# Spreading the last stage of a graph-and-feed-forward kernel over three groups

## The chip, the cores and the metric

The program runs on one core of one Trainium2 chip. The metric is its device time in microseconds (us), the median of several runs; lower is better. TensorE (PE in the rows) multiplies matrices, VectorE (DVE), ScalarE (ACT) and GpSimd (POOL) work on elements, SyncE (SP) issues transfers. Each engine runs its own list of instructions in order; the engines meet only at semaphores.

## The reference

64 tiles `x` of 128 nodes by 128 features, with an adjacency matrix each, go through two layers of a graph step and a feed-forward step. Every step has the form `x += f(layernorm(x))`. The first three steps are not touched by the change. The last one is, per token row `y` of a layer-normalised tile:

```python
t   = max_d (y[d] + Wt[f, d])            # for each of 512 features f: a max-plus product, plus bt
z   = max over 8 convex lines(t) mixed with max over 8 concave lines(t)      # piecewise linear in t
g   = sigmoid(y @ Wg + bg);  e = gelu(y @ Wc + bc)
out = (g * z + (1 - g) * e) @ Wd + bd;   x = x + out
```

## The kernel before

The stages run one after the other, each in a block of its own. The last one works in groups of `G4 = 4` tiles; there are `NG = 16` groups.

The max-plus product is not computed over all 128 columns `d`. For each token the largest 8 values of `y + mwrow` are found (`select`: MAX8, FIND_INDEX8, MATCH_REPLACE8, a cast of the indices in `hand_index`, and a further MAX8 for the largest value left over). A **batch** of 8 **candidates** is then evaluated for a tile: TensorE turns the indices into PSUM bank `BM` (`turn_onehots`, 8 transposes), ScalarE makes one-hot columns from them (`onehots`: Abs, then Relu, each on 128x1024), TensorE picks the rows of the transposed `Wt`, three bfloat16 matmuls for each candidate (L1275), into one of four PSUM banks `PS[u % 4]`. The first candidate of a batch is copied into the tile's accumulator `T[j]` by ScalarE (`first`, L1372), the other seven are folded in by VectorE (`maximum`, L1519). So each candidate is a **unit** `u`, and TensorE is at most four units ahead of VectorE (`cand_used`).

A token is **open** when the smallest value of its row of `T` is below what a value left over could still give. The open tokens of the four tiles are packed into one tile of **slots**: their numbers come from a small matmul (`F_SLOT`), VectorE makes selection matrices `slotm` (L1564), TensorE gathers the rows into `BM` (`F_ROWS`, L1304), ScalarE copies them to `YO` (L1443), TensorE transposes the selection matrices (`F_SLOTT`), ScalarE copies those to `slotT` (L1445), and then two more batches (16 candidates) are evaluated for the slots into `TO`. Four **merge** matmuls (L1326) scatter `TO` back and VectorE folds them into the four `T[j]`. Then TensorE transposes each `T[j]` into `BZ[j]` (L1339) and ScalarE copies it to `Zall` (L1463).

The **functions** of a group, four chunks `c` of 128 features: ScalarE evaluates six lines and hinges (L1408, L1410), GpSimd adds the first two (`pair`, L1200), VectorE adds the other four one at a time (`step`, L1532), TensorE computes two projections (L1245), ScalarE Tanh, Gelu and a scaling (L1419 to L1424), GpSimd combines them (`close`: L1207, L1210, L1213, three passes in a chain), TensorE multiplies by `Wd` into `BOUT` (L1147; `bdrow` first, L1143, in float32), VectorE adds `x` (`finish`).

Nothing plans this at run time: each engine's order is written out by hand. In `iteration(g)` all engines handle the four tile batches of group `g`, then the slots of the same group `g`, its merges and its transposes; the functions of group `g - 1` are put between them. TensorE's places for these are the tables `GATE_AFTER`, `GELU_AFTER` and `OUT_AFTER`, by unit number; VectorE's are `STEP_AFTER`. ScalarE's order is that of `iteration` in its block: six lines, three functions, then the one-hots of the next tile. The stage is 16 iterations and then a tail with the functions of group 15. SyncE stores each group when `out_made` allows it.

The single buffers that tie the parts together are `T` (one set of four accumulators), `YE` (candidates' values), `BM`, and `OHT` (two).

Of the kernel before, what the change touches and what calls it, by code (L numbers as in the profile page):

```python
# [13 lines left out]
P = 128  # L14
NT = 64
E = 8
NC = 4
# [31 lines left out]
def build(nc, a, out):  # L49
    with ExitStack() as ctx:  # L50
# [37 lines left out]
        bdrow = sb("bdrow", [1, G4 * P])  # L88
# [36 lines left out]
        class Carve:  # L125
# [4 lines left out]
            def __call__(self, n):  # L130
# [14 lines left out]
        b3, b3sum = carve(4 * P)[0:3, :], carve(4 * P)[0:3, :]  # L145
        b3p = [carve(2 * P).bitcast(BF16)[0:3, :] for _ in range(3)]
# [17 lines left out]
        loads += [(bdrow[:, j * P:(j + 1) * P], a["L1_ffn_bd"].rearrange("(o d) -> o d", o=1)) for j in range(G4)]  # L164
        loads += [(b3[i:i + 1, (1 + j) * P:(2 + j) * P], a[n].rearrange("(o d) -> o d", o=1) if j == 0 else a[n])
                  for i in range(3) for j, n in enumerate(["L0_gnn_bias", "L1_gnn_b_loop", "L1_gnn_bg_loop"])]
# [50 lines left out]
        with nc.Block() as block:  # L217
# [71 lines left out]
            def _(dve):  # L289
# [50 lines left out]
                for i in range(2):  # L340
                    link(dve.scalar_tensor_tensor(brows[:, :, 2 * i * P:2 * (i + 1) * P],
                                                  b3p[2].rearrange("p (w d) -> p w d", w=2), third[:, 2:3],
                                                  b3sum.rearrange("p (w d) -> p w d", w=2), ALU.mult, ALU.add))
# [760 lines left out]
        carve = Carve()  # L1104
        Zall = carve_ex(NC * GW)
        Z = [Zall[:, c * GW:(c + 1) * GW] for c in range(NC)]
        T = [carve_ex(NH) for _ in range(G4)]
        ring = [carve_ex(GW) for _ in range(8)] + [carve(GW) for _ in range(4)]
        TO = carve(NH)
        YE = carve(G4 * YW).rearrange("p (j w) -> p j w", j=G4)  # L1110
# [3 lines left out]
        xna, xT4 = [carve(GW) for _ in range(2)], carve(GW)  # L1114
# [7 lines left out]
        top = [carve(8) for _ in range(G4)]  # L1122
        topo = carve(R2)
        rest = carve(8 * G4)
        resto = carve(8)
        taken = carve(2)
# [39 lines left out]

        ENTRIES, STEPS = HINGES + 1, HINGES - 1

        GATE_AFTER, GELU_AFTER = [2, 10, 18, 38], [3, 11, 19, 40]
        OPEN_KNOWN, ROWS_TURNED = 30.5, 31.5  # L1170
        OUT_AFTER, LAST_OUT_AFTER = [24, 36, 46], 9
# [3 lines left out]
        BZ = [BFN[0], BFN[1], BM, BFN[0]]  # L1175
        with nc.Block() as block:
# [10 lines left out]
            def _(pool):  # L1187
                def candidates_of(g):

                    pool.wait_ge(xna_ready, g + 1)  # L1190
                    if g >= 1:
                        pool.wait_ge(bm_filled, (g - 1) * FILLS + F_ROWS + 1)
                    pool.tensor_tensor(YE[:, :, 0:P], per_tile(xna[g % 2]),
                                       mwrow[:, :].unsqueeze(1).to_broadcast([P, G4, P]), ALU.add).then_inc(y_made, 1)

                def pair(m, c):
# [5 lines left out]
                def close(m, c):  # L1202
# [13 lines left out]
                for g in range(NG + 1):  # L1216
                    m0 = (g - 1) * NC
                    if g >= 1:
                        pair(m0, 0)
                        pair(m0 + 1, 1)  # L1220
                        close(m0, 0)
                        pair(m0 + 2, 2)
                        close(m0 + 1, 1)
                        pair(m0 + 3, 3)
                    if g < NG - 1:
                        candidates_of(g + 1)
                    if g >= 1:
                        close(m0 + 2, 2)
                        close(m0 + 3, 3)

            @block.tensor
            def _(pe):
                def turn_onehots(q):

                    pe.wait_ge(index_ready, q + 1)
                    wait(pe, oh_differed, q)
                    for k in range(8):
                        last = pe.transpose(BM[:, :].bitcast(BF16)[:, k * P:(k + 1) * P],  # L1238
                                            idxb[q % ROUNDS][:, k:k + 1].to_broadcast([P, P]), identb[:, :])
# [11 lines left out]
                def beside(g, u):  # L1251

                    m0 = (g - 1) * NC
                    if u == 0 and g >= 1:
                        pe.wait_ge(z_ready, g * G4)
                    if u == LAST_OUT_AFTER and g >= 2:
                        out_matmuls(m0 - 1, NC - 1, g - 2)
                    if g >= 1:
                        for c in range(NC):
                            if GATE_AFTER[c] == u:  # L1260
                                function(m0 + c, c, 1)
                            if GELU_AFTER[c] == u:
                                function(m0 + c, c, 0)
                            if c < NC - 1 and OUT_AFTER[c] == u:
                                out_matmuls(m0 + c, c, g - 1)

                def candidates(q, g, u0, turn_next=None):


                    pe.wait_ge(oht_ready, q + 1)  # L1270
                    for k in range(8):
                        u = u0 + k
                        wait(pe, cand_used, g * USES + u - CB4 + 1)
                        for part in range(3):
                            last = pe.matmul(PS[u % CB4][:, :], OHT[q % 2][:, k * P:(k + 1) * P], WP[:, part, :],  # L1275
                                             start=(part == 0), stop=(part == 2))
                        last.then_inc(cand_summed, 1)
                        if u != G4 * R1 - 1:
                            beside(g, u)
                        if k == turn_next:  # L1280
                            turn_onehots(q + 1)

                def fill(g, f):
                    wait(pe, bm_read, g * FILLS + f)

                def iteration(g):
                    q0 = g * ROUNDS
                    for j in range(G4):
                        candidates(q0 + j, g, j * R1, turn_next=2 if j + 1 < G4 else None)
                    beside(g, OPEN_KNOWN)  # L1290

                    fill(g, F_SLOT)
                    pe.wait_ge(open_ready, g + 1)
# [5 lines left out]
                    beside(g, G4 * R1 - 1)  # L1299

                    fill(g, F_ROWS)
                    pe.wait_ge(slotm_ready, g * G4 + G4)
                    for j in range(G4):
                        last = pe.matmul(BM[:, 0:YW], slotm[j], YE[:, j, :], start=(j == 0), stop=(j == G4 - 1))  # L1304
                    last.then_inc(bm_filled, 1)
                    fill(g, F_SLOTT)
# [3 lines left out]
                    beside(g, ROWS_TURNED)  # L1310
                    pe.wait_ge(bm_read, g * FILLS + F_SLOTT + 1)
                    turn_onehots(q0 + 4)
                    candidates(q0 + 4, g, G4 * R1, turn_next=0)
                    candidates(q0 + 5, g, G4 * R1 + 8, turn_next=2 if g < NG - 1 else None)
                    fill(g, F_XT)
                    if g < NG - 1:
                        pe.wait_ge(oh_differed, q0 + ROUNDS + 1)
# [479 lines left out]
```

## Time and profile before

| | |
|---|---|
| median of 3 runs | 1891.95 us (1889.56 to 1892.45) |
| the profiled execution | 1891.7 us, its span 1889.8 us |
| last stage, from its first instructions to the end of the span | 637 to 1889.8 us |
| busy share of the span | PE 78%, DVE 71%, ACT 51%, POOL 21% |
| L1207, L1210, L1213 (GpSimd's `close`) | 1286, 1287, 1437 ns each, 64 of each |
| L1200 (`pair`), L1193 (candidates' values) | 1277 ns, 64; 1092 ns, 16 |

The engines' busy shares are means over stages with different limits, so the last stage is to be read by itself, over one iteration. In the rows, "idle before" is the time in which the engine sat idle before that instruction, with what ended it, and a row with xN sums N instructions that lie together.

### The profile page before, as it was taken

How to read it: one execution, taken by the hardware profiler on the slowest of the kernel's cores; microseconds unless marked ns; L12 is line 12 of the kernel's file. 1: busy time of each engine (PE TensorE's matmuls, PEld its weight loads, DVE VectorE, ACT ScalarE, POOL GpSimd, SP SyncE). 2: the span in 40 equal slices, each digit the busy share in tenths (PEclk: the TensorE clock that was granted, in tenths of full speed). 3: DMA queues.
4: the chain of work that ended last, by engine and by line, in shares of the span. 5: the costliest groups of instructions: out<-in, count | busy, mean ns of one | idle time of the engine just before them, and what ended most of it. 6: DMA issues, size and time to landing. Idle time of an engine off the chain costs nothing. (4 is left out here: it accounts for less than half of the span.)

```text
span 1889.8 us, 23994 instructions
## 1 busy us (share of the span) xinstructions
PE 1467.8 (78%) x7009; PEld 846.6 (45%) x7089; DVE 1338.9 (71%) x2995; ACT 963.3 (51%) x1438; POOL 394.0 (21%) x316
## 2 busy tenths in 40 slices
PE   1792999999979677868769778687687787876873
PEld 1571565666647333434434334344344343443432
DVE  5587544444437777787787887887887878878864
ACT  1660223333337327557466466574664665756734
POOL 1000000000001002232332232332322313323224
PEclk9795999999989889889889898898898998988986
DMA  6110000000000000000000000000000000000000
GB/s 160 45 44 1 1 0 0 0 0 0 0 1 0 1 1 1 1 6 6 1 6 3 4 6 1 6 6 1 7 6 1 6 1 6 6 1 6 6 1 12
DMA packets 27422, 17.11 MB, mean 9 GB/s; under 512 B 3243, under 2 KB 25020, under 8 KB 27324
## 3 DMA queue, kind: packets, MB, share of 16 engines
q1 hardware_dynamic: 25212, 11.75, 2.3%
q10 hardware_dynamic: 2112, 4.19, 0.8%
q8 instruction: 45, 0.74, 0.2%
q14 instruction: 53, 0.43, 0.1%
HBM read 11.74 MB, written 4.19 MB: 8 GB/s over the span
## 5 line engine op out<-in xcount | busy, mean ns | idle before, releaser
L1275 PE MATMUL ps<-WP,work 128*128 128x512 bf16 x2224 | 568.9, 396 | 124.7 <-ACT work L1363 117.5
L1519 DVE SCALAR_TENSOR_TENSOR EX<-ps,work,EX 128x512 f32<-128x512 f32 x512 | 382.9, 748 | 136.0 <-PE ps L1275 94.0
L1275 PEld LDWEIGHTS ps<-WP,work 128*128 128x128 bf16 x2304 | 221.1, 101 | 417.1 <-ACT work L1363 138.1
L817 ACT ACTIVATE work<-ps,c,sc 128x512 f32<-128x512 f32 x128 | 99.7, 779 | 246.6 <-PE ps L773 246.4
L1519 DVE SCALAR_TENSOR_TENSOR work<-ps,work 128x512 f32<-128x512 f32 x240 | 180.0, 750 | 56.9 <-PE ps L1275 40.6
L842 DVE SCALAR_TENSOR_TENSOR work<-ps,nc,WB 128x512 f32<-128x512 f32 x128 | 95.9, 750 | 153.7 <-PE ps L778 150.9
L1207 POOL TENSOR_TENSOR work<-work 128x512 f32<-128x512 f32 x64 | 82.3, 1286 | 508.8 <-DVE work L1532 508.8
L785 PEld LDWEIGHTS ps<-Wo,work 128*128 128x128 f32 x1024 | 132.9, 191 | 61.0 <-issue 46.2
L1410 ACT ACTIVATE EX<-EX,HO,HW 128x512 f32<-128x512 f32 x192 | 143.3, 803 | 0.0
L785 PE MATMUL ps<-Wo,work 128*128 128x128 f32 x1024 | 136.4, 277 | 4.1 <-DVE work L842 4.1
L778 PE MATMUL ps<-work,W 128*128 128x512 f32 x256 | 133.1, 602 | 1.3
L1361 ACT ACTIVATE work<-ps,work 128x1024 bf16<-128x1024 bf16 x96 | 106.2, 1106 | 50.6 <-PE ps L1238 50.6
L773 PE MATMUL ps<-work,W 128*128 128x512 f32 x256 | 130.3, 601 | 0.7 <-ACT work L811 0.7
L1200 POOL TENSOR_TENSOR work<-EX 128x512 f32<-128x512 f32 x64 | 81.8, 1277 | 233.7 <-ACT EX L1410 229.3
L756 POOL TENSOR_TENSOR X<-X,CW 128x512 f32 x16 | 20.3, 1270 | 484.1 <-DVE work L348 484.1
L1532 DVE SCALAR_TENSOR_TENSOR work<-EX,HS,work 128x512 f32<-128x512 f32 x128 | 113.1, 883 | 10.3 <-ACT EX L1410 9.8
L1532 DVE SCALAR_TENSOR_TENSOR work<-work,HS 128x512 f32<-128x512 f32 x128 | 107.0, 836 | 7.3 <-ACT work L1410 6.7
L1363 ACT ACTIVATE work<-work,ones 128x1024 bf16<-128x1024 bf16 x96 | 110.2, 1148 | 3.1
L1238 PE MATMUL ps<-identb,work 128*128 128x128 bf16 x768 | 72.8, 251 | 33.6 <-ACT work L1445 18.3
L1238 PEld LDWEIGHTS ps<-identb,work 128*128 128x128 bf16 x768 | 62.0, 114 | 79.5 <-issue 38.1
L1410 ACT ACTIVATE work<-EX,HO,HW 128x512 f32<-128x512 f32 x128 | 94.8, 801 | 0.0
L1213 POOL TENSOR_TENSOR work<-work 128x512 f32<-128x512 f32 x64 | 92.0, 1437 | 5.0
(290 smaller groups left out, 2174.3 us busy)
## 6 DMA issues: line engine op xcount, KB each, us to landing
work<-in_adj_dram SPq DMA_DIRECT2D x16, 256.0 KB, 2.7
out_dram<-work SPq DMA_DIRECT2D x16, 256.0 KB, 2.3
W<-in_L_ffn_W_dram SPq DMA_DIRECT2D x2, 512.0 KB
Wo<-in_L_ffn_Wo_dram SPq DMA_DIRECT2D x1, 512.0 KB
WtS<-in_L_ffn_Wt_dram SPq DMA_DIRECT2D x1, 256.0 KB
Wc<-in_L_ffn_Wc_dram SPq DMA_DIRECT2D x1, 256.0 KB
Wg<-in_L_ffn_Wg_dram SPq DMA_DIRECT2D x1, 256.0 KB
Wd<-in_L_ffn_Wd_dram SPq DMA_DIRECT2D x1, 256.0 KB
```

Of the source, the lines that this page charges most:

```text
L773: pe.matmul(PS[1 + e % 2][:, :], W1[:, e, :], xT4[p], start=True, stop=True).then_inc(h1_summed, 1)
L778: pe.matmul(PS[3 + e % 2][:, :], W2[:, e, :], h1[e % 2], start=True, stop=True).then_inc(h2_summed, 1)
L785: last = pe.matmul(PS[5 + p][:, j * P:(j + 1) * P], h2[e % 2][:, j * P:(j + 1) * P], Wo[:, e, :], start=(e == 0 and j == 0), stop=(e == E ...
L817: act.activation(h1[e % 2], PS[1 + e % 2][:, :], ACT.Relu, bias=c1[:, e:e + 1], scale=sc1[:, e:e + 1]).then_inc(h1_ready, 1)
L842: dve.scalar_tensor_tensor(h2[e % 2].rearrange("p (t n) -> p t n", n=P), PS[3 + e % 2][:, :].rearrange("p (t n) -> p t n", n=P), nc2[:, e: ...
L1238: last = pe.transpose(BM[:, :].bitcast(BF16)[:, k * P:(k + 1) * P], idxb[q % ROUNDS][:, k:k + 1].to_broadcast([P, P]), identb[:, :])
L1275: last = pe.matmul(PS[u % CB4][:, :], OHT[q % 2][:, k * P:(k + 1) * P], WP[:, part, :], start=(part == 0), stop=(part == 2))
L1361: act.activation(OHD, BM[:, :].bitcast(BF16), ACT.Abs, bias=minus_p).then_inc(oh_differed, 1)
L1363: act.activation(OHT[q % 2], OHD, ACT.Relu, bias=ones[:, 0:1], scale=-1.0).then_inc(oht_ready, 1)
L1410: last = act.activation(dst, Z[c], ACT.Relu, bias=HO[:, i - 1, c:c + 1], scale=HW[:, i - 1, c:c + 1])
L1519: dve.scalar_tensor_tensor(dst, PS[u % CB4][:, :], bound, dst, ALU.add, ALU.max).then_inc(cand_used, 1 if second_of is None else 2)
L1532: dve.scalar_tensor_tensor(acc[m % 2], ring[m % 2 * ENTRIES + n + 2], HS[:, n + 1, c:c + 1], acc[m % 2], ALU.mult, ALU.add).then_inc(stepp ...
```

## The change

1. **Three groups at once.** Iteration `g` now holds the tile batches of group `g`, the packing, slot batches, merges and transposes of `g - 1`, and the functions of `g - 2`. There are 18 iterations: number 0 has only tiles, 1 has no functions, 16 has no tiles, 17 has only functions.
2. **Order of batches**: T0, T1, T2, S0, S1, T3 (S0 and S1 of the group before), then the merges and transposes; the first four candidates of the next group's T0 lie between those transposes. The packing is done in pieces during T0 and T1.
3. **Buffers**: two sets of `T`, `YE`, `top`, `rest`, three of `xna`; the additional ones lie in `M1`, which the last stage does not otherwise use.
4. **VectorE**: the selection of tiles 0 to 2 of the next group lies beside S0, S1, T3, that of tile 3 at the head of the iteration. The copies into `PMALL` and `taken` are gone (the slot numbers are written to `PMALL` directly, ScalarE copies `taken`), and the per-group `OPEN` operation becomes two operations at the very end. The merges do not wait for each other.
5. **Bias row**: `bdrow` (float32) becomes `bdrows`, three bfloat16 parts; it is made in the first block from `b3`, which is 640 instead of 512 columns wide, by four further instructions of VectorE; the transfers are one fewer.

The diff at its core shows the engines' parts in the order GpSimd, TensorE, ScalarE, VectorE.

```diff
-                pe.matmul(BOUT[:, :], ones[0:1, :], bdrow[:, :], start=True, stop=False, skip_group_check=True)
+                pe.matmul(BOUT[:, :], onesb[0:3, :], bdrows[:, :, :].rearrange("p j d -> p (j d)"), start=True, stop=False, skip_group_check=True)
...
+            order = [("T", g, 0), ("T", g, 1), ("T", g, 2), ("S", g - 1, 0), ("S", g - 1, 1), ("T", g, 3)]
...
+        BZ = [BFN[0], BM, BFN[1], BFN[0]]
...
+                for g in range(NG + 2):
+                    m0 = (g - 2) * NC
+                    if g >= 2:
+                        pair(m0)
+                        if g >= 3:
+                            close(m0 - 1)
+                        pair(m0 + 1)
+                    if g + 1 < NG:
+                        candidates_of(g + 1)
+                    if g >= 2:
+                        close(m0)
+                        pair(m0 + 2)
+                        close(m0 + 1)
+                        pair(m0 + 3)
+                        close(m0 + 2)
+                close(NG * NC - 1)
...
+                FUNCTIONS = {("T0", 4): (0, 1), ("T0", 6): (0, 0), ("T1", 5): (1, 1), ("T1", 7): (1, 0),
+                             ("T2", 7): (2, 1), ("S0", 1): (2, 0), ("S1", 7): (3, 1), ("T3", 1): (3, 0)}
+                OUTS = {("T0", 5): 2, ("T1", 6): 3, ("T2", 4): 0, ("S1", 4): 1}
...
+                        if at == ("T0", 4):
+                            slot_numbers(g - 1)
+                        elif at == ("T1", 0):
+                            slot_rows(g - 1)
+                        elif at == ("T1", 2):
+                            slots_turned(g - 1)
+                TURNS = [("T0", 2), ("T1", 4), ("T2", 1), ("S0", 1), ("S1", 1), ("T3", 1)]
...
+                        merges(g - 1)
+                        for j in range(G4):
+                            turn_z(g - 1, j)
+                            if ("T", g + 1, 0) in NUMBER:
+                                candidate(("T", g + 1, 0), j)
...
+                    onehots(("T", g, 1))
+                    if g >= 2:
+                        act.wait_ge(z_ready, (g - 1) * G4)
                     lines(0, 0, ENTRIES)
                     functions(0)
+                    first(("T", g, 1))
+                        act.copy(YO, BM[:, 0:YW])
+                        act.copy(taken[:, 2 * (g - 1):2 * g], BM[:, P:YW]).then_inc(bm_read, 1)
+                    lines(1, 0, 1)
...
                         act.copy(slotT, BM[:, :]).then_inc(bm_read, 1)
+                    lines(1, 1, 2)
+                    onehots(("T", g, 2))
+                    lines(1, 2, ENTRIES)
+                    if g >= 1:
+                        normalised(g + 1)
                     functions(1)
+                    first(("T", g, 2))
+                    onehots(("S", g - 1, 0))
+                    lines(2, 0, ENTRIES)
                     functions(2)
+                    first(("S", g - 1, 0))
+                    onehots(("S", g - 1, 1))
                     lines(3, 0, 3)
+                    onehots(("T", g, 3))
                     lines(3, 3, ENTRIES)
+                    first(("T", g, 3))
                     functions(3)
+                    onehots(("T", g + 1, 0))
...
                         for j in range(G4):
...
+                            if j == 0:
+                                first(("T", g + 1, 0))
...
+                STEPS_AT = {("T0", 4): (0, 0), ("T0", 6): (0, 1), ("T1", 3): (0, 2), ("T1", 5): (0, 3),
+                            ("T2", 1): (1, 0), ("T2", 3): (1, 1), ("T2", 5): (1, 2), ("T2", 7): (1, 3),
+                            ("S0", 4): (2, 0), ("S0", 6): (2, 1), ("S1", 4): (2, 2), ("S1", 6): (2, 3),
+                            ("T3", 4): (3, 0), ("T3", 6): (3, 1)}
+                SELECT_AT = {"S0": 0, "S1": 1, "T3": 2}
+                        for part in range(SELECT_PARTS):
+                            select(g, 3, part)
+                        open_tokens(g - 1)
+                            if slots and (name, k) == ("T0", 5):
+                                slots_of(g - 1)
+                            if slots and (name, k) == ("T1", 4):
+                                slot_candidates(g - 1, 0)
+                            if slots and (name, k) == ("T1", 6):
+                                slot_candidates(g - 1, 1)
...
+                            if j in (1, 3):
+                                step(g, 3, 2 + j // 2)
```

## Rows read from the trace of the kernel before

**Rows 1.** Windows: us, then each engine's busy us, PEclk, DMA; 14 iterations
```profile
751.90:1805.60 1053.70, 811.67 (x3934) 433.73 (x4004) 851.50 (x1672) 638.78 (x892) 310.82 (x240) 0.89 0.01 4
```

**Rows 2.** Waits in those 14 iterations: who for whom, total us, times, longest
```profile
DVE EX L1519 <- PE ps L1275: 78.7, 82, 2.3
DVE work L1519 <- PE ps L1275: 34.5, 67, 1.8
...
ACT work L1443 <- PE ps L1304: 147.5, 14, 10.5
...
PE ps L1275 <- ACT work L1363: 102.1, 56, 2.9
```

**Rows 3.** Timeline of DVE in group 0: start, us, instruction
```profile
655.22 0.69 DVE L1551 TENSOR_REDUCE work<-EX 128x1 f32<-128x512 f32 x1
...
662.86 0.69 DVE L1551 TENSOR_REDUCE work<-EX 128x1 f32<-128x512 f32 x1
...
669.36 0.69 DVE L1551 TENSOR_REDUCE work<-EX 128x1 f32<-128x512 f32 x1
```

**Rows 4.** Timeline of DVE in the iteration from 1129 us
```profile
1130.82 0.87 DVE L1564 TENSOR_SCALAR work<-coli,work 128x128 f32<-128x128 f32 x4
...
1139.64 0.29 DVE L1481 MAX8 work<-work 128x8 f32<-128x128 f32 x1
...
1141.14 0.29 DVE L1481 MAX8 work<-work 128x8 f32<-128x128 f32 x1
...
1159.38 3.33 DVE L1519 SCALAR_TENSOR_TENSOR EX<-ps,work,EX 128x512 f32<-128x512 f32 x4 [0.56 <-PE ps L1326]
...
1169.46 0.75 DVE L1519 SCALAR_TENSOR_TENSOR EX<-ps,work,EX 128x512 f32<-128x512 f32 x1 [0.55 <-PE ps L1275]
1170.13 0.74 DVE L1532 SCALAR_TENSOR_TENSOR work<-EX,HS,work 128x512 f32<-128x512 f32 x1
1170.79 1.60 DVE L1519 SCALAR_TENSOR_TENSOR EX<-ps,work,EX 128x512 f32<-128x512 f32 x2
```

**Rows 5.** Timeline of POOL beside DVE's copy L1568 and its second cast
```profile
1134.05 1.09 POOL L1193 TENSOR_TENSOR work<-work,mwrow 128x512 f32<-128x512 f32 x1 [6.42 <-PE ps L1304]
...
1134.24 0.92 DVE L1568 COPY work<-work 128x2 f32<-128x2 f32 x1 [1.24 <-ACT work L1443]
...
1137.92 1.16 DVE L1493 CAST work<-work 128x8 bf16<-128x8 uint32 x1
```

**Rows 6.** VectorE's steps, groups by line: busy us, mean ns, idle before
```profile
L1532 DVE SCALAR_TENSOR_TENSOR work<-EX,HS,work 128x512 f32<-128x512 f32 x128 | 113.1, 883 | 10.3 <-ACT EX L1410 9.8
...
L1532 DVE SCALAR_TENSOR_TENSOR work<-work,HS 128x512 f32<-128x512 f32 x128 | 107.0, 836 | 7.3 <-ACT work L1410 6.7
```

**Rows 7.** Timeline of ACT over tile 1, and the last copies to Zall
```profile
1174.32 0.69 ACT L1372 ACTIVATE EX<-ps,work 128x512 f32<-128x512 f32 x1 [0.97 <-PE ps L1275]
1174.91 0.80 ACT L1408 ACTIVATE EX<-EX,K,A 128x512 f32<-128x512 f32 x1
...
1180.89 1.10 ACT L1361 ACTIVATE work<-ps,work 128x1024 bf16<-128x1024 bf16 x1
...
1184.15 0.69 ACT L1372 ACTIVATE EX<-ps,work 128x512 f32<-128x512 f32 x1 [0.97 <-PE ps L1275]
...
1838.53 2.05 ACT L1463 COPY EX<-ps 128x512 f32<-128x512 f32 x4 [4.31 <-PE ps L1339]
```

**Rows 8.** Timeline of PE: a projection, then six matmuls of two units
```profile
1129.91 0.16 PE L1294 MATMUL ps<-work,tri 128*128 128x4 bf16 x1 [5.66 <-DVE work L1554]
...
1148.33 1.02 PE L1245 MATMUL ps<-work,Wg 128*128 128x512 f32 x2
1149.19 1.46 PE L1275 MATMUL ps<-WP,work 128*128 128x512 bf16 x6
```

**Rows 9.** Windows with PE's granted clock: packing, and tiles 0 and 1
```profile
1129.80:1136.50 6.70, 3.43 (x16) 2.70 (x16) 5.18 (x17) 0.86 (x2) 2.37 (x3) 0.50 0.00 0
...
1170.00:1176.00 6.00, 3.91 (x22) 2.16 (x22) 5.36 (x10) 4.99 (x7) 0.00 (x0) 1.00 0.00 0
```

More of the change, by code:

```diff
@@ L1267, in candidates @@
[L1267 to L1293, printed above, removed]
+                def candidate(b, k):
+                    u, q = UNIT[b] + k, NUMBER[b]
+                    if k == 0:
+                        pe.wait_ge(oht_ready, q + 1)
+                    wait(pe, cand_used, u - CB4 + 1)
+                    for part in range(3):
+                        last = pe.matmul(PS[u % CB4][:, :], OHT[q % 2][:, k * P:(k + 1) * P], WP[:, part, :],
+                                         start=(part == 0), stop=(part == 2))
+                    last.then_inc(cand_summed, 1)
@@ L1342, in _, with turn_z @@
-                turn_onehots(0)
-                for g in range(NG):
+                def turn_z(h, j):
+                    pe.wait_ge(cand_used, MERGE[h] + j + 1)
+                    if j == 0:
+                        wait(pe, gelu_ready, h * NC)
+                    elif j == 1:
+                        pe.wait_ge(bm_read, (h + 1) * FILLS)
+                    elif j == 2:
+                        wait(pe, tanh_ready, h * NC)
+                    else:
+                        pe.wait_ge(z_ready, h * G4 + 1)
+                    for c in range(NC):
+                        last = pe.transpose(BZ[j][:, c * P:(c + 1) * P], T[h % 2][j][:, c * P:(c + 1) * P], ident[:, :])
+                    last.then_inc(z_turned, 1)
@@ new lines, in iteration @@
+                def iteration(g):
+                    for name in NAMES:
+                        b = (name[0], g if name[0] == "T" else g - 1, int(name[1]))
+                        for k in range(8):
+                            if b in NUMBER and not (b == ("T", g, 0) and k < 4 and g >= 2):
+                                candidate(b, k)
+                            beside(g, name, k)
+                            if (name, k) in TURNS:
+                                turn_next(g, b)
+                        if name == "T3" and 1 <= g <= NG:
+                            x_turned(g - 1)
+                    if 1 <= g <= NG:
+                        merges(g - 1)
+                        for j in range(G4):
+                            turn_z(g - 1, j)
+                            if ("T", g + 1, 0) in NUMBER:
+                                candidate(("T", g + 1, 0), j)
@@ L1344, in _ @@
+                turn_onehots(("T", 0, 0))
+                for g in range(NG + 1):
                     iteration(g)
@@ L1471, in _ @@
-                first(0, 0)
-                for g in range(NG + 1):
+                normalised(1)
+                onehots(("T", 0, 0))
+                first(("T", 0, 0))
+                for g in range(NG + 2):
                     iteration(g)
@@ new lines, in maximum @@
+                def maximum(b, k):
+                    kind, g, j = b
+                    u = UNIT[b] + k
+                    second = k == 1 and b in FIRST
+                    dve.wait_ge(cand_summed, u + 1)
+                    if second:
+                        dve.wait_ge(first_ready, FIRST[b] + 1)
+                    else:
+                        dve.wait_ge(cand_used, u)
+                    dst = T[g % 2][j] if kind == "T" else TO
+                    bound = top[g % 2][j][:, k:k + 1] if kind == "T" else topo[:, 8 * j + k:8 * j + k + 1]
@@ L1614, in _ @@
                 link = Chain(dve, o_steps)
+                left = resto.rearrange("p (g k) -> p g k", k=8)[:, :, 0]
+                bounds = taken.rearrange("p (g k) -> p g k", k=2)
+                link(dve.tensor_tensor(OPEN[:, :], left, bounds[:, :, 1], ALU.is_gt))
+                link(dve.tensor_tensor(OPEN[:, :], OPEN[:, :], bounds[:, :, 0], ALU.mult))
                 link(dve.tensor_scalar(S[0], PMALL[:, :], float(P), None, ALU.is_gt))
```

422 lines of the change are left out of this document (209 added, 213 removed).

## The prediction

> **What bounds the kernel now.** I read the windows first, over 14 iterations of the last stage [rows 1]: 1053.7 us, so 75.26 us for one. Busy in one are TensorE 58.0, VectorE 60.8, ScalarE 45.6, GpSimd 22.2. No engine is full, so time goes to waits. Next the waits of the same stretch [rows 2]: VectorE waits for TensorE 78.7 + 34.5 us, with smaller ones of the same view 147.9 in all, 10.6 an iteration. It is thus occupied for 64.7 of the 75.26, and is the engine nearest to the bound. Two places make its waits. In the packing the engines run in turns: ScalarE is idle 10.5 us each time before it copies the gathered rows, and TensorE waits for one-hots from ScalarE (102.1 in all) there and in the tiles. In the tiles ScalarE sets the pace: from the first candidate of one tile to that of the next it takes 9.83 us (1174.32 to 1184.15), of which it idles only 0.97 [rows 7], while VectorE needs 6.50 for a tile with nothing beside it [rows 3]. After the packing ScalarE has little to do. So there is imbalance in time, and VectorE pays it twice.
>
> **VectorE's prices.** A bare tile (seven units and the minimum) is 6.50; one with a selection inside is 7.64, so that costs 1.14 [rows 3]. A unit behind another is 0.86 (1.60 - 0.74); a step between two units makes 1.33 of this 0.86, so 0.47; a step beside no unit takes 0.66 (1170.13 to 1170.79). A selection in one piece is 1.50 (1139.64 to 1141.14). The four selection matrices take 0.87, with their scalar operation about 1.0; the four merges take 3.33 [rows 4]. I check these on the iteration of before: 4 tiles 26.0, 2 selections inside 2.3, 2 in one piece 3.0, 10 steps inside 4.7 and 6 outside 4.0, opening, slot numbers and matrices 1.4, two slot selections 2.9, the copies and the `OPEN` operation 0.8, 15 slot units 12.9, merges 3.4, `finish` 0.6: 62.0.
>
> To it come waits that stand as busy time. The copy L1568 of 128x2 elements took 0.92 and ended as GpSimd's L1193 did (1134.05 + 1.09); the cast L1493 took 1.16, where the other casts of the same view take 0.17 [rows 5]; the steps have means of 883 and 836 ns, beside 0.74 of the undisturbed one in the timeline, 1.8 us for 16 [rows 4, 6]. Together 3.6, and 65.6 in all against 64.7 occupied: the prices hold within 1 us and lean high.
>
> **The change, part by part.** *VectorE in a full iteration after:* tiles 26.0, 15 slot units 12.9, three selections inside 3.4, one at the head with the opening 1.8, slot numbers and matrices 1.0, slot selections 2.9, 14 steps inside 6.6 and 2 outside 1.3, `finish` 0.6. The merges lose their wait for each other; they write different tiles, so I price them like step and unit, 0.67 each, 2.7 (bounds: 0.67 and 0.86, a difference of 0.8). Sum 59.2. The steps and casts meet GpSimd as before; I keep 3.6 (bounds 1.8 and 5.7, the latter below).
>
> *What hides the packing.* Slot numbers, rows, transposes and their copies come between units of T0 and T1. TensorE has for an iteration 48 units of 0.65 (six matmuls lie 0.216 apart), 31.1, and 8 projections of 0.86, 6.9 [rows 8]; merges, `Wd` products and transposes I estimate at 14 from their places in the same timeline: 52, so 12 below VectorE, and the four banks of lead take up each insertion of 0.5 to 1.7. ScalarE has 46, 18 below. GpSimd has 22. None becomes a bound on its total.
>
> *What is late next.* I lay an iteration out, 0 being VectorE's last unit of T3. Merges 0 to 3 with two steps end at 4.75, selection and opening at 6.55. TensorE transposes tile `j` when merge `j` is folded in and puts a candidate between: the last transpose ends at 5.6, the turn of T1's indices at 6.7. ScalarE has z copied by 6.3 (0.5 each [rows 7]) and only then, because its order says so, makes T1's one-hots (2.29, from 1180.89 to 1184.15 less 0.97 idle), to 8.9. The lines begin there; two are done at 10.4, GpSimd's `pair` (1.28) at 11.8. VectorE reaches the step behind T0's unit 4 at 9.9 and waits until 11.9: 2.0 lost. Its T1 then begins at 17.0 and T2 at 27.9; ScalarE, which has been busy without a break, gives T2's first candidate at 28.1, another 0.2. For S0 it is just in time (37.3 against 37.2) and from S1 on it is ahead. Stalls 2.2 (bounds: 0 if the pieces slip together, 4.5 if each handoff up to S0 adds 0.5). The functions' closings, the stores and the wait of `function(0, 1)` for all z copies lie beside this; behind that waiting projection stand slot numbers and units 5 to 7 of T0, but it is free at 8.0, when unit 4 is. Period: 59.2 + 3.6 + 2.2 = 65.0, less 0.5 for the lean: **64.5**, against 75.26.
>
> *The ends.* Group 0's minimum of T2 starts at 669.36, so the tiles of before end near 676.5; without the two selections inside (2.3) and with three for group 1 (4.1) I get 678.3. Group 1 has no steps: 1.8 + 26.0 + 1.0 + 2.9 + 12.9 + 3.4 less the last minimum 0.7 is 47.3, to 725.6. Then 14 full iterations (groups 2 to 15), 903. Iteration 16 has slots and functions alone; ScalarE's order puts the first slot unit behind three chunks of functions, near 28, then 15 units with steps, merges and transposes: 50 (bounds 44 and 58). The tail of functions alone is as before: from the end of the last z copy (1838.53 + 2.05) to 1889.8, 49.2, with 1.0 for one more `Wd` product ahead of it and two small operations at the end. The first block gets four further instructions on 3 partitions and wider ones, each below the 0.87 of four narrow ones [rows 4]; I take 1.6 (bounds 0 and 3). Iterations: two part-iterations more than before, which cost 30 and 50, are in this sum.
>
> 725.6 + 903 + 50 + 50.2 + 1.6 = 1730.4 us of span, 1.9 more for the time (1891.7 to 1889.8 before): **1732 us**. The profiled execution stands 0.25 below the median, which I ignore. The bias row in bfloat16 takes a place on TensorE where it has slack: 0.
>
> **Where the Trainium skill bears on it.** VectorE's copy that ends with GpSimd's operation is told in the page "SBUF — State Buffer", "SBUF: two separate sides": VectorE and GpSimd share a port pair that one instruction locks whole, also when VectorE reads two operands in SBUF, as the steps do, and not the units, which read one in PSUM. The trace agrees: units have no such excess. By this rule the number of meetings decides; the first rival works that out from rows. A second rule speaks against the change: "TensorE: Matmul & The Clock Gate", "A second HAM failure mode: psum-queue depth-cycling", says that TensorE waiting a little between groups of matmuls as it goes round its banks can swing between its two clocks. The trace disagrees so far [rows 9]; the last rival prices it.
>
> **The rivals.** (1) *More meetings of VectorE and GpSimd.* GpSimd is busy 22.2 of 64.5, 34%; 26 operations of VectorE are of the kinds that lost time (16 steps, 6 casts, 4 matrices); 26 x 0.34 x 0.65 (half an operation of 1.28) is 5.7, not 3.6. Period 66.6, 1761 us. For it: the closings now lie beside the matrices and the slot casts. Against: before, meetings were as likely and cost 3.6. (2) *ScalarE paces every batch.* Six at 9.83 [rows 7] are 59.0, the merges and first transposes 6.0, the head 1.8, the wait in T0 2.0: 68.8, 1792 us. For it: one-hots stand behind functions in ScalarE's order. Against: S0, S1 and T3 have fewer lines between them. (3) *The packing is not hidden*: `slotT` or `YO` arrives late and VectorE waits for most of what it waits now, period 72, 1837 us. (4) *Slower than before: TensorE's clock.* After an idle of 5.66 us the granted clock was 0.50 over the packing [rows 8, 9], and with waits up to 2 us in the tiles it stayed 1.00. If waits of 0.5 to 1 us at every bank left it at 0.50 for a share f of the time, TensorE's 52 would take 52 / (1 - f/2); at two thirds 78, 1921 us. It decides from a period of 75.9, which is f = 0.63 ((1889.8 - 827.4) / 14). Against: nowhere in the tiles does the clock fall.
>
> **How the numbers follow.** Forecast 0.70, (1) 0.14, (2) 0.08, (3) 0.03, (4) 0.05. The forecast's own range, from its bounds (period 62 to 66.5, ends 8 us either way), is 1690 to 1765; with (1) and (2) the range is 1690 to 1792. A measurement can tell 0.2% (about 4 us) from no change. Faster is the forecast with (1), (2) and most of (3): 0.94; within 0.2% 0.01; slower 0.05.
>
> **What would show it.** Right: a period near 64.5 in VectorE's minima; TensorE's clock 1.00 between group 2 and 15; ScalarE's wait for the gathered rows under 2 us; one VectorE wait of about 2 us in each iteration, before the step (0, 0), whose releaser is GpSimd's `pair`; other waits of VectorE for TensorE nearly gone. Wrong: many waits of VectorE of 1 us before `maximum` at batch starts (rival 2), steps with means over 900 ns (rival 1), a clock below 0.9 (rival 4), or iteration 16 over 60 us.

## The result

The changed kernel takes 1823.61 us (1821.11 to 1825.37, 4 runs) against 1892.2 of before: ratio 0.9639, 95% interval 0.9627 to 0.9651. It is faster by 69 us, and the prediction of 1732 us, range 1690 to 1792, was wrong: the sign was right, but the gain is 69 us where 160 were forecast. In the table, VectorE is "occupied" for the period less its waits.

| | before | forecast | after |
|---|---|---|---|
| span | 1889.8 | 1730.4 | 1822.4 |
| period of an iteration, groups 2 to 15 | 75.3 | 64.5 | 70.9 |
| of it VectorE waits | 10.6 | 2.2 | 9.4 |
| of it VectorE is occupied | 64.7 | 62.3 | 61.6 |
| granted clock of TensorE in that stretch | 0.89 | 1.00 | 0.93 |

The page of the profile after, its parts 1 and 2 (busy share by engine; tenths in 40 slices), and then the window of the 14 full iterations, which answers to [rows 1] (us, busy us of PE, PEld, DVE, ACT, POOL, granted clock; the last two numbers are the DMA share and GB/s):

```profile
PE 1474.4 (81%) x6987; PEld 820.3 (45%) x7073; DVE 1327.5 (73%) x2954; ACT 966.4 (53%) x1454; POOL 411.5 (23%) x316
...
PEclk9795899999998979999998998998999989989996
...
729.30:1722.50 993.20, 820.23 (x3891) 409.74 (x3966) 822.28 (x1601) 641.82 (x906) 319.01 (x234) 0.93 0.01 4
```

993.2 / 14 is 70.94. VectorE's waits in it, against [rows 2] (who for whom: total us, times, longest):

```profile
DVE work L1609 <- ACT work L1453: 34.8, 14, 2.7
DVE work L1622 <- ACT EX L1482: 28.2, 14, 2.9
DVE EX L1609 <- PE ps L1289: 25.0, 27, 2.3
DVE M L1609 <- PE ps L1289: 23.7, 28, 2.3
DVE EX L1609 <- ACT EX L1453: 10.8, 8, 1.6
DVE M L1609 <- ACT M L1453: 6.1, 6, 1.4
```

With small ones these are 131.4, or 9.4 an iteration. The second line, 2.0 each time, is the wait before step (0, 0) that was forecast. The first, 2.5 each, is the wait before the slots' first candidate, forecast as just in time. The next two, 3.5 an iteration together, are waits for candidates in T1 and T2 that were not forecast. The last two, 1.2 an iteration together, stand before T2's first candidate, where 0.2 was forecast.

The view puts the wait before step (0, 0) down to ScalarE. By the ends of the operations it is GpSimd's `pair` (L1228) that comes last, as forecast:

```profile
1167.65 3.62 ACT L1482 ACTIVATE EX<-EX,HO,HW 128x512 f32<-128x512 f32 x5
1168.52 1.26 POOL L1228 TENSOR_TENSOR work<-EX 128x512 f32<-128x512 f32 x1 [15.35 <-ACT EX L1482]
1169.89 1.68 DVE L1622 SCALAR_TENSOR_TENSOR work<-EX,HS,work 128x512 f32<-128x512 f32 x1 [1.97 <-ACT EX L1482]
```

`pair` ends at 1169.78 and the step begins at 1169.89; the line that the step also needs is the second of the five, done near 1169.1.

What the other waits rest on is seen in one timeline (start, us, engine, line; in brackets the idle time before and what ended it), at T1's end and in T2:

```profile
1185.94 1.63 ACT L1461 ACTIVATE M<-X,NMR,RSTD 128x128 f32<-128x128 f32 x4
1187.64 1.27 POOL L1221 TENSOR_TENSOR work<-M,mwrow 128x512 f32<-128x512 f32 x1 [5.35 <-ACT M L1461]
1188.87 1.27 POOL L1235 TENSOR_TENSOR work<-work 128x512 f32<-128x512 f32 x1
1190.22 1.27 POOL L1238 TENSOR_TENSOR work<-work 128x512 f32<-128x512 f32 x1
1190.84 0.82 PE L1289 MATMUL ps<-WP,work 128*128 128x512 bf16 x3 [2.43 <-DVE EX L1609]
1191.57 1.60 POOL L1241 TENSOR_TENSOR work<-work 128x512 f32<-128x512 f32 x1
1193.22 0.60 PE L1146 MATMUL ps<-bdrows,onesb 3*128 3x512 bf16 x1 [1.56 <-POOL work L1241]
1193.76 2.08 PE L1150 MATMUL ps<-Wd,work 128*128 128x128 f32 x8
...
1197.15 0.75 DVE L1609 SCALAR_TENSOR_TENSOR EX<-ps,work,EX 128x512 f32<-128x512 f32 x1 [2.28 <-PE ps L1289]
```

GpSimd idles 5.35 us until ScalarE has normalised the next group (L1461), because `candidates_of` stands ahead of `close` in its order. So `close` (L1235 to L1241) ends at 1193.2. TensorE has come to the `Wd` product of chunk 0, which needs it, and behind it in TensorE's order stand the candidates. Its clock has fallen meanwhile: the eight small matmuls of L1150 take 2.08 us, which elsewhere in this trace take 1.05. VectorE starves for 2.28. The windows over the same place and over T1 before it show the clock (last three numbers: granted clock as a share of full speed, DMA share, GB/s). Of TensorE's two levels, 1.2 and 2.4 GHz, 0.50 is the lower; a number between 0.50 and 1.00 is the mean of a window that holds both:

```profile
1174.00:1177.00 3.00, 2.25 (x11) 1.61 (x13) 2.96 (x6) 1.04 (x3) 0.10 (x1) 0.72 0.00 0
...
1180.00:1186.00 6.00, 6.00 (x35) 3.53 (x34) 5.60 (x17) 5.46 (x8) 1.81 (x1) 1.00 0.00 0
...
1190.00:1194.00 4.00, 1.60 (x5) 0.56 (x6) 3.87 (x5) 3.97 (x5) 3.44 (x4) 0.80 0.13 37
1194.00:1197.20 3.20, 3.20 (x12) 2.17 (x13) 0.92 (x3) 2.31 (x4) 1.35 (x1) 0.50 0.00 0
```

An iteration earlier, the rest of the chain, from TensorE's projection for chunk 2 to VectorE's first unit of S0:

```profile
1127.67 1.02 PE L1276 MATMUL ps<-work,Wg 128*128 128x512 f32 x2
1128.73 0.69 ACT L1491 ACTIVATE work<-ps,bgh 128x512 f32<-128x512 f32 x1 [4.11 <-PE ps L1276]
1130.88 0.69 ACT L1494 ACTIVATE work<-ps,PT 128x512 f32<-128x512 f32 x1 [1.47 <-PE ps L1276]
1131.47 0.71 ACT L1496 ACTIVATE work<-work 128x512 f32<-128x512 f32 x1
1132.08 0.68 ACT L1453 ACTIVATE work<-ps,work 128x512 f32<-128x512 f32 x1
1132.89 0.75 DVE L1609 SCALAR_TENSOR_TENSOR work<-ps,work 128x512 f32<-128x512 f32 x1 [2.63 <-ACT work L1453]
```

The late candidates make the projections late, ScalarE stands idle for 4.11 and 1.47 us until they come, and the first candidate (L1453), which does not need them, comes after the functions in its order.

### The profile page after: what moved, and what is told of

Its sections match the earlier page's. It is cut to its first block and busy times, and to the rows that moved or that the text cites. A ratio compares the mean times of both kernels' runs of the same rounds, so it can differ in the third digit from the quotient of the medians.

```text
span 1822.4 us, 23844 instructions
## 1 busy us (share of the span) xinstructions
PE 1474.4 (81%) x6987; PEld 820.3 (45%) x7073; DVE 1327.5 (73%) x2954; ACT 966.4 (53%) x1454; POOL 411.5 (23%) x316
## 5 line engine op out<-in xcount | busy, mean ns | idle before, releaser
L1289 PE MATMUL ps<-WP,work 128*128 128x512 bf16 x2218 | 611.5, 402 | 116.7 <-DVE work L1609 45.0
L1289 PEld LDWEIGHTS ps<-WP,work 128*128 128x128 bf16 x2304 | 212.3, 102 | 427.3 <-DVE work L1609 109.9
L1609 DVE SCALAR_TENSOR_TENSOR EX<-ps,work,EX 128x512 f32<-128x512 f32 x224 | 166.9, 745 | 46.0 <-PE ps L1289 27.6
L1609 DVE SCALAR_TENSOR_TENSOR M<-ps,work,M 128x512 f32<-128x512 f32 x224 | 166.9, 745 | 37.9 <-PE ps L1289 23.7
L1228 POOL TENSOR_TENSOR work<-EX 128x512 f32<-128x512 f32 x64 | 95.6, 1494 | 409.5 <-ACT EX L1482 409.2
L1622 DVE SCALAR_TENSOR_TENSOR work<-EX,HS,work 128x512 f32<-128x512 f32 x128 | 124.6, 973 | 37.5 <-ACT EX L1482 36.7
L1235 POOL TENSOR_TENSOR work<-work 128x512 f32<-128x512 f32 x64 | 81.8, 1278 | 250.8 <-DVE work L1622 250.8
L1622 DVE SCALAR_TENSOR_TENSOR work<-work,HS 128x512 f32<-128x512 f32 x128 | 111.7, 872 | 1.0
L1150 PE MATMUL ps<-Wd,work 128*128 128x128 f32 x512 | 85.1, 319 | 15.0 <-POOL work L1241 14.0
L1150 PEld LDWEIGHTS ps<-Wd,work 128*128 128x128 f32 x512 | 79.2, 227 | 31.6 <-POOL work L1241 17.4
```

Source lines behind the costliest of these rows:

```text
L1609: dve.scalar_tensor_tensor(dst, PS[u % CB4][:, :], bound, dst, ALU.add, ALU.max).then_inc(cand_used, 2 if second else 1)
L1622: dve.scalar_tensor_tensor(acc[m % 2], ring[m % 2 * ENTRIES + n + 2], HS[:, n + 1, c:c + 1], acc[m % 2], ALU.mult, ALU.add).then_inc(stepp ...
```

## The experiments

All times are against runs of the kernel before on the same chip; "period", "waits" and "occupied" are VectorE's, an iteration, over groups 2 to 15.

| kernel | time, us | ratio, 95% interval | period | waits | occupied | clock |
|---|---|---|---|---|---|---|
| changed | 1823.6 | 0.9639 (0.9627-0.9651) | 70.9 | 9.4 | 61.6 | 0.93 |
| e1 close first | 1768.9 | 0.9366 (0.9342-0.9391) | 67.1 | 4.6 | 62.5 | 0.97 |
| e2 product later | 1766.9 | 0.9340 (0.9324-0.9355) | 66.8 | 4.4 | 62.4 | 0.96 |
| e3 firsts before functions | 1784.8 | 0.9420 (0.9391-0.9448) | 68.4 | 6.1 | 62.3 | 0.93 |
| e4 two lines first | 1753.2 | 0.9267 (0.9244-0.9290) | 65.9 | 4.7 | 61.2 | 0.97 |
| e5 = e1 + e4 | 1735.6 | 0.9179 (0.9164-0.9194) | 64.6 | 3.3 | 61.3 | 0.98 |
| e6 = e1 + e3 + e4 | 1713.4 | 0.9059 (0.9044-0.9074) | 63.3 | 1.9 | 61.4 | 0.97 |
| e7 = e6, narrow GpSimd | 1639.0 | 0.8665 (0.8650-0.8679) | 59.0 | 1.2 | 57.8 | 1.00 |
| e8 changed, clock kept up | 1790.2 | 0.9466 (0.9451-0.9482) | 68.5 | 6.3 | 62.2 | 0.97 |
| e9 = e6, casts later | 1698.2 | 0.8980 (0.8966-0.8993) | 62.1 | 1.7 | 60.4 | 0.99 |
| e10 changed, bias row float32 | 1835.3 | 0.9704 (0.9691-0.9717) | 71.6 | 9.0 | 62.6 | 0.93 |
| e11 before, one-hots earlier | 1836.3 | 0.9712 (0.9697-0.9727) | | | | |
| e12 = e9, steps later | 1703.7 | 0.9013 (0.8969-0.9057) | 62.8 | 1.7 | 61.2 | 0.98 |

**e1: GpSimd's order.**

```diff
+                    if g >= 2:
+                        close(m0)
                     if g + 1 < NG:
                         candidates_of(g + 1)
                     if g >= 2:
-                        close(m0)
                         pair(m0 + 2)
```

> Changed: GpSimd's candidates_of(g + 1) comes after close(m0) instead of ahead of it. Theory A: in the changed kernel candidates_of waits for ScalarE's normalised(g + 1), close(m0) stands behind it, TensorE's out product of chunk 0 (placed after T2's unit 4) waits 1.6 us for close, runs on at a granted clock near 0.5, and VectorE starves for 2.3 us there and for most of its 2.5 us before S0. Then the TensorE wait is gone, the clock in T2 is 1.00, VectorE's idle falls by about 4.5 of 9.4 us an iteration, time near 1761 us (1750 to 1775). Rival B: ScalarE's order (functions ahead of the first candidate) sets these waits and the block on TensorE only hides it: the wait at T2's unit 5 goes, that before S0 stays, time 1785 to 1805. Rival C: the slack is taken by the next wait: over 1810.

Measured 1768.9 us, 55 below the changed kernel. VectorE's waits, in all over the 14 iterations:

```profile
DVE work L1623 <- ACT EX L1483: 28.3, 14, 2.9
DVE work L1610 <- ACT work L1454: 16.7, 13, 1.9
DVE M L1610 <- PE ps L1290: 8.3, 11, 1.1
DVE EX L1610 <- PE ps L1290: 6.6, 7, 1.9
```

Over the 14 iterations, waits for TensorE fell from 49 to 15 us, those before T2's first candidate from 17 to 2, those before S0 from 35 to 17, as theory A says; 4.8 us of waits an iteration went. Rival C falls, and so does rival B as the sole cause, though the 16.7 us before S0 stay. Occupied time rose by 0.9. At least a part of that is in VectorE's casts, whose mean went from 276 to 414 ns: `close` now lies beside other work of VectorE (e7 shows what such meetings cost).

**e2: the product's place**, `("T2", 4): 0` to `("S0", 4): 0` in `OUTS`.

> Changed: TensorE's out product of chunk 0 moves from after T2's unit 4 to after S0's unit 4; GpSimd's order stays. Theory A: same gain as with GpSimd's order mended, near 1761 us (1750 to 1775), since the block on TensorE goes either way. Rival: what costs is that GpSimd is late as a whole (its later pair and close are late too), then the gain is less than half of the other kernel's, over 1790.

Measured 1766.9, 57 us below the changed kernel: the same gain by the other end of the same wait. What cost the time was TensorE blocked with candidates behind it, not GpSimd's lateness as such.

**e3: ScalarE's first candidates**, `first(("T", g, 2))` ahead of `functions(1)` and `first(("S", g - 1, 0))` ahead of `functions(2)`.

> Changed: ScalarE takes the first candidate of T2 and of S0 ahead of the three functions that stood before it. Theory A: the 1.2 us before T2 go, and the wait before S0 (2.5 us) falls to what TensorE's lateness itself sets, the 2.3 us wait at T2's unit 5 stays: 2.5 to 3.5 us an iteration, 1775 to 1790 us. Rival B (ScalarE's order is the whole of it): 3.7 us or more, below 1772. Rival C: the functions then run later, the projections' banks come free later, and no more than 1 us is left: over 1808.

Measured 1784.8 (1774.8 to 1786.9), within theory A's range: VectorE's wait for ScalarE's first candidates, 52 us in all in the changed kernel, is gone but for 1.6, and its waits for TensorE stay (54 us against 49).

**e4: ScalarE's two lines ahead of the one-hots.**

```diff
-                    onehots(("T", g, 1))
                     if g >= 2:
                         act.wait_ge(z_ready, (g - 1) * G4)
-                    lines(0, 0, ENTRIES)
+                    lines(0, 0, 2)
+                    onehots(("T", g, 1))
+                    lines(0, 2, ENTRIES)
```

> Changed: ScalarE makes the first two lines of chunk 0 ahead of T1's one-hots, so GpSimd's pair and VectorE's step (0, 0) can start 2.3 us earlier. Simple theory: VectorE's 2.0 us wait before that step goes, 28 us in all, 1795 us. Rival: ScalarE is busy almost without a break from the z copies to T2's first candidate, so VectorE arrives there earlier and waits the 2.0 us there: 1818 to 1826 us.

Both theories missed: 1753.2, a gain of 70 where 28 or nothing was expected. The wait before step (0, 0) fell only from 28.2 to 10.7 us in all, because the third line, which the step needs too, still stands behind the one-hots. The rest is a chain, read from the two traces; no run takes its links one by one. `close` of the chunk before follows `pair` on GpSimd and now begins earlier. In the changed kernel its last two passes (L1238, L1241) lie over VectorE's selection matrices (L1647), and TensorE waits for those:

```profile
1171.10 1.60 POOL L1238 TENSOR_TENSOR work<-work 128x512 f32<-128x512 f32 x1
1172.34 2.05 DVE L1647 TENSOR_SCALAR work<-coli,PMALL 128x128 f32<-128x128 f32 x4
1172.78 1.32 POOL L1241 TENSOR_TENSOR work<-work 128x512 f32<-128x512 f32 x1
1174.53 0.69 PE L1310 MATMUL ps<-work 128*128 128x130 f32 x4 [2.99 <-DVE work L1647]
```

In e4 the last pass ends at 1143.10, only 0.4 us after the matrices begin, and they take half the time:

```profile
1141.49 1.61 POOL L1241 TENSOR_TENSOR work<-work 128x512 f32<-128x512 f32 x1
1142.73 1.05 DVE L1648 TENSOR_SCALAR work<-coli,PMALL 128x128 f32<-128x128 f32 x4
```

The matrices' group in the changed kernel and, in the second fence, in e4 (count | busy us, mean ns), and then TensorE's wait for them in either:

```profile
L1647 DVE TENSOR_SCALAR work<-coli,PMALL 128x128 f32<-128x128 f32 x52 | 25.4, 549 | 0.5
```

```profile
L1648 DVE TENSOR_SCALAR work<-coli,PMALL 128x128 f32<-128x128 f32 x56 | 14.4, 318 | 0.5
```

```profile
PE ps L1310 <- DVE work L1647: 41.3, 14, 3.0
```

```profile
PE ps L1310 <- DVE work L1648: 8.5, 14, 0.6
```

With that wait went the fall of the clock in T1 (1.00 in e4 from 1125 to 1160 us, where T0 and T1 lie) and most of ScalarE's waits for the gathered rows and the turned matrices (58 us in all, now 13). Of the later waits, VectorE's for TensorE fell from 49 to 20 us in all; TensorE's for `close` in T2 fell only from 20.4 to 17.0, and the clock still falls there.

**e5 and e6: the orders together.**

> Changed together: GpSimd's close(m0) ahead of candidates_of(g + 1), and ScalarE's two lines of chunk 0 ahead of T1's one-hots. Each alone left 4.6 and 4.7 us of VectorE's waits an iteration, of different kinds. Theory: the wait before step (0, 0) falls from 2.0 to 0.7, TensorE's wait for close is gone and the matrices meet no GpSimd pass: period about 64, 1726 us (1715 to 1740). Rival: ScalarE is then without slack up to S0, and the first candidates of T2 and S0 take over what is freed: 1745 or more.

> As the kernel before it, and ScalarE takes the first candidates of T2 and S0 ahead of the functions. Theory: the rest of the wait before S0 (1.2 us an iteration) goes, 1705 to 1718 us. Rival: the projections' banks come free later and TensorE's waits grow by as much: within 5 us of the kernel without it.

1735.6 and 1713.4, both within the range of the theory. The gains do not add up, 55 + 70 became 88: the orders cure parts of one chain. In e5 VectorE still waits 22.7 us in all before S0, and in e6 no more.

**e7: GpSimd's share of the occupied time.** As e6, with `pair` and `close` on columns 0 to 63, as `acc[m % 2][:, 0:64]`. It leaves the other 448 columns of the functions out.

> As the kernel with three orders changed, but GpSimd's pair and close work on 64 of the 512 columns (the other columns of the functions are left out of the result). Lock theory: VectorE's steps, casts and selection matrices wait while GpSimd reads SBUF, which is 2.8 to 3.3 of the 62.4 us that VectorE is occupied for; with GpSimd's passes a quarter as long or less the steps' mean falls to about 750 ns, occupied time to 59.5 to 60.5 and the time by 30 to 45 us. Rival: the long steps have another cause (ScalarE's or TensorE's reads): means stay over 800 ns and the gain is under 12 us, from shorter chains alone.

1639.0, 74 below e6: more than the 30 to 45 of the lock theory, and the rival falls. Occupied time went from 61.44 to 57.77, where 59.5 to 60.5 was expected; waits from 1.9 to 1.2. The steps and casts of e6 and of e7:

```profile
L1625 DVE SCALAR_TENSOR_TENSOR work<-EX,HS,work 128x512 f32<-128x512 f32 x115 | 108.4, 943 | 14.1 <-ACT EX L1483 14.0
...
L1581 DVE CAST work<-work 128x8 bf16<-128x8 uint32 x81 | 42.3, 522 | 3.1
```

```profile
L1629 DVE SCALAR_TENSOR_TENSOR work<-EX,HS,work 128x512 f32<-128x512 f32 x128 | 95.9, 749 | 19.6 <-ACT EX L1487 18.9
...
L1585 DVE CAST work<-work 128x8 bf16<-128x8 uint32 x83 | 13.8, 167 | 3.2
```

So GpSimd's passes cost VectorE 3.7 us an iteration, a cast of eight elements 0.36 on average. For the steps, which read two operands in SBUF, this is the rule of the Trainium skill, "SBUF — State Buffer", "SBUF: two separate sides", and the trace agrees: 943 ns with the full passes, 749 with the narrow ones. The casts read one operand; by which path they meet GpSimd no run here shows. Of the 75 us between the two profiled spans the 14 periods explain 61, iteration 16 (52.0 against 46.3 us) 5.7 and the tail (46.4 against 37.4) 9.0; what lies ahead of them is 0.5 longer.

**e8: TensorE's clock.** In the changed kernel, before the wait for the matrices:

```diff
                     pe.wait_ge(bm_read, h * FILLS + F_ROWS)
+                    for i in range(9):
+                        pe.matmul(BM[:, :], identb[:, :], WP[:, 0, :], start=True, stop=True)
                     pe.wait_ge(slotm_ready, h * G4 + G4)
```

> The changed kernel, with nine idle-time matmuls of 512 bfloat16 columns on TensorE where it waits 3.0 us for the selection matrices (what they write is overwritten). Clock theory: the granted clock no longer falls to 0.7 in T1 of every iteration, rows and transposes of the packing and the four units beside them run at full speed, ScalarE gets the rows 0.7 us earlier, VectorE's waits of 0.5 us in T1 go: 1 to 1.5 us an iteration, 1802 to 1812 us. Rival: the clock there costs nothing, since later waits set the pace: 1819 to 1828 us.

1790.2: a gain of 33 us from nine matmuls whose result is overwritten, 2.5 an iteration, where 1 to 1.5 was expected. The timeline of e8 at that place:

```profile
1157.04 2.12 PE L1309 MATMUL ps<-WP,identb 128*128 128x512 bf16 x9 [0.83 <-DVE PMALL L1645]
1159.13 1.16 PE L1312 MATMUL ps<-work 128*128 128x130 f32 x8
1160.13 1.46 PE L1289 MATMUL ps<-WP,work 128*128 128x512 bf16 x6
```

The granted clock stays 1.00 here (1157 to 1170 us); in the changed kernel it was 0.72 over this place. VectorE's two waits for TensorE in T1 (0.5 and 0.6 us) are gone, and so is most of the 1.4 before T2's first candidate (4 us in all for 17); the wait before S0 fell from 35 to 28. The estimate counted T1 alone. The wait in the middle of T2 stays (2.1 to 2.3 us), for `close` is still late there and the clock still falls.

**e9 and e12: VectorE's places.** e9 begins the selections beside S0 and T3 at unit 3; e12 moves the steps (0, 0) and (0, 1) to units 5 and 7 of T0.

> As the kernel with three orders changed, and VectorE's selections beside S0 and T3 begin three units later, so that their casts (0.9 us each where they meet GpSimd's closing passes, 0.17 alone) come after the passes. Lock theory: 1.5 us an iteration, 1690 to 1697 us. Rival: the meetings move to the steps, or the later selection delays the next group's one-hots: 1708 or more.

> As the kernel with later selections, and VectorE's steps (0, 0) and (0, 1) one unit later in T0. The wait before step (0, 0), 0.7 us in each iteration, is covered by a unit that lies ready: 0.5 to 0.8 us an iteration, 1687 to 1692 us. Rival: the step then meets GpSimd's closing passes and the matrices do too: 1696 or more.

e9 has 1698.2, a gain of 15 us, just short of the 16 to 23 expected; the casts' mean fell from 522 to 305 ns. e12 has 1703.7 with runs from 1697.9 to 1714.9; its interval holds e9's ratio, so no gain is seen. Its wait before step (0, 0) is gone, but the matrices' mean rose from 345 to 487 ns, as the rival says.

**e10: the bias row.** `bdrow` in float32 and its four transfers again.

> The changed kernel with the bias row in float32 again (one matmul of 1x512 float32 for 3x512 bfloat16, the same four small transfers as before; the preparation of the bfloat16 row stays). Theory that it costs nothing, since TensorE has slack: within 3 us of 1823.6. Rival: the product stands on the chain wait for close, bias row, Wd products, units of T2, at the lower clock, so its 0.6 us more stand in VectorE's wait in every iteration: 8 to 12 us slower, 1832 to 1836.

1835.3: 11.7 us slower, in the rival's range. The product takes 2.07 us there at the lower clock, for 0.60 in the changed kernel:

```profile
1195.68 2.07 PE L1148 MATMUL ps<-bdrow,ones 1*128 1x512 f32 x2 [1.43 <-POOL work L1243]
```

VectorE's longest wait behind it grew from 2.3 to 3.7 us, as the rival says. But while its waits for TensorE grew from 49 to 61 us in all, those before T2's first candidate and before S0 shrank from 52 to 34, and the 0.65 us more an iteration stand in occupied time (61.6 to 62.6, the steps' mean 945 to 1039 ns), not in the sum of the waits. So the time bears the rival out and the place only in part.

**e11: the kernel before with another order.**

```diff
                     lines(0, 0, ENTRIES)
+                    tile_onehots(1)
                     functions(0)
-                    tile_onehots(1)
+                    tile_first(1)
```

and likewise for tiles 2 and 3. `tile_first` makes the first candidate, which stood at the end of `tile_onehots`.

> The kernel before, with one thing changed: ScalarE makes the next tile's one-hots ahead of the three functions of a chunk, not behind them. If ScalarE's order sets the pace of tiles 0 to 2 (9.83 us each at 0.97 idle), TensorE's waits of 2.0, 1.4 and 1.1 us for one-hots go, and 2 to 4 us an iteration with them: 1830 to 1860 us. Rival: ScalarE is full there, the order within a tile cannot matter: 1885 to 1895 us.

1836.3, 55 us below the kernel before. ScalarE's first candidates in its trace:

```profile
1139.54 0.69 ACT L1372 ACTIVATE EX<-ps,work 128x512 f32<-128x512 f32 x1
...
1148.29 0.68 ACT L1372 ACTIVATE EX<-ps,work 128x512 f32<-128x512 f32 x1
...
1157.04 0.68 ACT L1372 ACTIVATE EX<-ps,work 128x512 f32<-128x512 f32 x1
```

8.75 from tile to tile, against 9.83 in [rows 7], and TensorE's waits for one-hots fell from 102 to 48 us in all. One order within the old structure gives four fifths of what the whole change gives as it stands.

## Why the prediction was wrong

**What held.** The reading of before: waits in the packing and ScalarE's pace in the tiles (e11 confirms the second). VectorE's occupied time, 62.3 forecast, 61.6 measured, with 57.8 left in e7, where GpSimd's passes are narrow, and 59.2 less 0.5 in the sum. The meetings with GpSimd, 3.6 in the sum, 3.7 by e7 (in e6). The wait before step (0, 0), 2.0, to the tenth, and behind `pair` as forecast. The independent merges: two lie in 1.40 us, so 0.66 apart.

**What failed** is the term "What is late next", 2.2 us for VectorE's waits. It measured 9.4. The error of the span by parts:

| part | forecast | measured | error |
|---|---|---|---|
| to the last unit of group 1's T3 | 727.2 | 729.3 | +2.1 |
| 14 periods | 903 | 993.2 | +90.2 |
| iteration 16, to the last z copy | 50 | 53.5 | +3.5 |
| tail | 50.2 | 46.4 | -3.8 |

The step that failed is the sentence "The functions' closings, the stores and the wait of `function(0, 1)` for all z copies lie beside this". I laid out three engines and of GpSimd's queue only `pair`. So the schedule lacked the one place where TensorE waits for GpSimd with candidates behind it. The diff shows both halves: `candidates_of` ahead of `close(m0)`, and `OUTS` with `("T2", 4): 0`. e1 and e2 each give about 55 of the 92 us by curing either. Behind it stood a second omission, that T0's wait makes `close` of the chunk before meet the matrices (e4, 70 us); ScalarE's wait for the gathered rows, forecast under 2 us, was 2.3.

With both mended (e5) the period is 64.6, almost the 64.5 of the forecast. That is in part luck: waits are 3.3 where 2.2 was forecast, occupied time 61.3 where 62.3 was.

**The clock** was rival (4), given 0.05 because it never fell in the tiles before. It did fall, in two places of each iteration: in T1 after a wait of TensorE of 3.0 us, and in T2 over waits of 2.4 and 1.6 us; before, waits of up to 2.0 left it at 1.00 [rows 9]. It did not decide the sign, but e8 puts 33 us on the place in T1. My "two thirds of the time" priced only the extreme; 0.93 on average was enough to lengthen the chain. The Trainium skill, "TensorE: Matmul & The Clock Gate", "A second HAM failure mode: psum-queue depth-cycling", has the clock swing where TensorE idles a little between groups of matmuls. That swings would come was the better forecast than mine, but the trace agrees only in part: here they came with the long waits named, while from 1140 to 1170 us, among waits of TensorE of up to 0.8 us, the clock was 1.00.

**The bias row**, costed at 0 because TensorE has slack, is worth 11.7 us (e10), 9.1 of them as 0.65 in each of 14 periods. The product stands on the chain that e1 cuts and takes 1.5 us longer there; 0.65 of that remain in the period. Slack on the total did not hide it at a place where everything waits.

**Rival (2)**, ScalarE's pace, was named with the right wait (one-hots and firsts behind functions) but priced by ScalarE's own work; the timeline shows ScalarE standing 4.11 and 1.47 us for projections there, and e3 took 39 us by letting the first candidates pass. It was a second cause beside GpSimd's order, and its sign, waits of 1 us and more before first candidates, did show. **Rival (1)** is refuted as the cause: its 5.7 is 3.7 in e6, and occupied time in the changed kernel is below the forecast. Its sign, steps with means over 900 ns, showed all the same (948 for one form of the step, 821 for the other), so it was no good sign.

**The range** failed for one reason: its bound of 4.5 on the waits came from adding 0.5 to each handoff of the same hand schedule, and a missing chain has no such bound. (The upper end of the forecast's own range should also read 1768, not 1765, from its bounds; this changes nothing.)

## What to carry to other kernels

When instructions are ordered by hand over several engines, write out every engine's queue, the idle one too: an engine at 23% busy can stand in front of the one that matters by what it waits for itself. Ask at each wait of the busiest feeder what stands behind it. And try one engine's order alone before a restructuring: the four order changes here (e9) gave 125 us on top of the change's 69, one alone gave 55 without it.

## What the runs showed of the hardware that was not expected

- Nine matmuls of no use (2.1 us) in a 3 us wait of TensorE made the kernel 33 us faster, by the granted clock (0.93 to 0.97 over the stretch).
- A cast of 128x8 elements, 0.17 us alone, takes 0.9 where it meets a pass of GpSimd (0.87 at 1152.33 us in the changed kernel, beside L1241); moving two selections of an iteration with their casts by three units gave 15 us.
- Two gains of one chain neither add nor cancel: 55 and 70 gave 88, and e4's 70 came from a reordering whose own wait was 28.
- Left open: how e4's 70 us divide over the links of its chain, and whether e9 and e12 differ.
